# GpSimd's first weight subtractions re-ordered at the turn to the experts, the first rows loaded one stage earlier, and the runs of the first attention written out

**Profile.** How to read it: one execution, slowest core, us unless ns; L and a number is a source line. 1 busy time by engine, 2 the same in 40 slices (tenths; PEclk the granted TensorE clock), 3 DMA queues, 4 the chain that set the end, 5 groups by cost and what they waited for, 6 DMA issues and landing times. The chain is left out here.

```text
span 2906.4 us, 70966 instructions
## 1 busy us (share of the span) xinstructions
PE 2663.2 (92%) x24258; PEld 1841.6 (63%) x24258; DVE 2342.6 (81%) x4825; ACT 2138.6 (74%) x3183; POOL 956.2 (33%) x875
## 2 busy tenths in 40 slices
PE   5879999899999999977989999999999978999998
PEld 2343333333333334435578989888898968999997
DVE  7848989888988888875767777777777767999997
ACT  1269999999999999971057777777777756777775
POOL 1300000000000000000024545444454556999997
PEclk9989999999999999998989999999999988999999
DMA  3279201010101010004100000000000016777775
GB/s 110 80 216 325 53 2 31 3 31 2 31 3 31 2 31 2 2 23 136 35 14 21 26 23 24 24 23 26 22 26 24 23 54 210 222 222 221 221 227 130
DMA packets 169351, 212.95 MB, mean 73 GB/s; under 512 B 15872, under 2 KB 153472, under 8 KB 167040
## 3 DMA queue, kind: packets, MB, share of 16 engines
q1 hardware_dynamic: 154560, 190.32, 21.4%
q0 software_dynamic: 14528, 19.40, 3.2%
HBM read 133.49 MB, written 76.19 MB: 72 GB/s over the span
## 5 line engine op out<-in xcount | busy, mean ns | idle before, releaser
L488 ACT ACTIVATE big<-ps,big 128x1024 f32<-128x1024 f32 x1024 | 1052.5, 1159 | 39.4 <-PE ps L587 36.2
L587 PE MATMUL ps<-big 128*32 128x512 f16 x8192 | 571.5, 381 | 41.3 <-DVE big L519 17.3
L600 PE MATMUL ps<-big 128*32 128x512 f32 x4096 | 537.6, 595 | 46.3 <-ACT big L476 46.0
L587 PEld LDWEIGHTS ps<-big 128*32 128x32 f16 x8192 | 235.9, 97 | 527.0 <-issue 330.6
L543 DVE TENSOR_TENSOR big<-big 128x1024 f32<-128x1024 f32 x320 | 396.5, 1239 | 99.2 <-ACT big L488 78.9
L1033 POOL TENSOR_TENSOR w_parts<-extra,w_parts 128x512 fp32r<-128x512 f32 x256 | 329.7, 1293 | 438.0 <-ACT w_parts L1260 435.7
L545 DVE TENSOR_TENSOR big<-big 128x1024 f32<-128x1024 f32 x320 | 396.3, 1239 | 11.0
L452 POOL COPY big<-big 128x512 f32 (+1 forms) x16 | 22.4, 1400 | 1099.0 <-DVE big L526 1099.0
L1674 POOL TENSOR_TENSOR e_parts<-big,e_parts 128x512 fp32r<-128x512 f32 x228 | 306.8, 1827 | 20.9 <-ACT e_parts L1767 20.9
L1244 ACT ACTIVATE big<-ps 128x512 f32<-128x512 f32 x256 | 149.5, 596 | 213.0 <-PE ps L1095 178.1
L1093 PE MATMUL ps<-v_hi,w_parts 128*128 128x256 f32 x1024 | 305.4, 298 | 0.0
(11 more groups left out here) (208 smaller groups left out, 5924.5 us busy)
## 6 DMA issues: line engine op xcount, KB each, us to landing
big<-w_in SPq DMA_DIRECT2D x78, 1024.0 KB, 8.0
x_slots<-big SPq DMA_DIRECT2D x34, 1040.0 KB, 11.9
big<-qk_scr SPq DMA_DIRECT2D x64, 256.0 KB, 6.4
big<-x_slots SPq DMA_DIRECT2D x39, 260.0 KB, 2.7
qk_scr<-big SPq DMA_DIRECT2D x64, 128.0 KB, 1.9
big<-b_in SPq DMA_DIRECT2D x39, 128.0 KB, 8.3
big<-x_in SPq DMA_DIRECT2D x8, 512.0 KB, 7.6
big<-xT_in SPq DMA_DIRECT2D x4, 1024.0 KB, 10.5
```

The lines of the kernel that those rows point to most:

```text
L488: nc.scalar.activation(probs[:, g % RING_P, 2 * (u % 2):2 * (u % 2) + 2, :], ps[:, at:at + 2, :], ACT.Exp, bias=bound[hb]).then_inc(exp_do ...
L587: last = nc.tensor.matmul(ps[32 * j:32 * j + 32, at + a, :], kst[hb][:, P * k + 32 * j:P * k + 32 * j + 32], qst[hb][:, 2048 * half + 512 ...
L600: last = nc.tensor.matmul(ps[32 * j:32 * j + 32, PS_O, :], vh[hb][:, 4 * r + j, :], probs[:, g % RING_P, j, :], start=(r == 0), stop=(r == ...
```

**Timings so far.**

- median of 3 runs: 2908.96 us (2906.51 to 2909.88)
- the profiled execution: 2908.21 us
- its span, first to last instruction: 2906.4 us
- PE busy: 2663.2 us (92%)
- DVE busy: 2342.6 us (81%)
- ACT busy: 2138.6 us (74%)
- POOL busy: 956.2 us (33%)
- mean granted TensorE clock: 0.979

**Reference program.**

```python
# layer 0: group norm, then attention with 8 heads of 32 channels, l2-normalised q and k
attn = softmax(einsum('bhsd,bhtd->bhst', q, k) * temperature)
x = x + w_proj @ (attn @ v)
# layer 1: attention over 4096 tokens, the 32 best keys of each row
t = t + softmax(top_k(q @ k.T, 32)) @ v_sel          # on layer-normalised t
# layer 1: eight experts, the two best of each token
top_w, top_i = top_k(ln(t) @ Wg + bg, 2)
for e in range(8):
    h = gelu(ln(t) @ W1[e] + b1[e])
    out = out + w_dense[:, e:e+1] * (h @ W2[e] + b2[e])
```

**Patch.** Three things change.

1. `runs` in `attention_0` no longer has a loop: PE, ACT and DVE get all 16 runs written out, with constants where registers stood.
2. `first_slot` on POOL is laid out anew. Pieces 0 and 1 come ahead of the scatter of tile 30; piece 2 behind that scatter and a wait for `norm_ready` of tile 31 (L1450 done); piece 3 behind a wait for `hits_ready` of tile 31; pieces 4 to 7 behind the scatter of tile 31 and a wait for the 16th step of the slot tables (L1558 done).
3. Slot 0's rows and its `b1` are loaded by SP inside `attention_1`, behind a wait for `row_free` (all indirect transfers landed), in place of the first two loads of SP's list in `experts`. Their tiles and semaphores are created earlier for that.

```diff
+        def load_first(sp):
+
+            sp.dma_start(xr[0], x_slots[0:SLOT, :].rearrange("(t p) c -> p t c", p=P)).then_inc(x_loaded[0], 16)
+            sp.dma_start(b1_t[0], b1[0:1, :, :].rearrange("e p h -> (e p) h")).then_inc(b1_loaded[0], 16)
...
     def runs(eng, body):
...
-        body(0, 0, 0, 0)
-        with eng.Fori(0, RUNS // 4 - 1) as i:
-            for k in (1, 2, 3, 4):
-                body(i * 4 + k, i + k // 4, k // 2 % 2, k % 2)
-        for n in range(RUNS - 3, RUNS):
+        for n in range(RUNS):
             body(n, n // 4, n // 2 % 2, n % 2)
...
             for b in range(2):
                 store_tok(TT - 2 + b, b)
+            sp.wait_ge(row_free, 32 * TT)
+            load_first(sp)
...
+            first_slot((0, 1))
             scatter(TT - 2)
-            first_slot(range(HC // 2))
+            pool.wait_ge(norm_ready, TT)
+            first_slot((2,))
+            pool.wait_ge(hits_ready, TT)
+            first_slot((3,))
             row_again(TT - 2)
             scatter(TT - 1)
+            pool.wait_ge(table_step, TABLE_STEPS)
             first_slot(range(HC // 2, HC))
             row_again(TT - 1)
...
-            slot_tables(nc, Chain(dve, table_step), tables, cst, PS_K, owner, slot_expert, slot_base)
+            ch = Chain(dve, table_step)
+            slot_tables(nc, ch, tables, cst, PS_K, owner, slot_expert, slot_base)
+            assert ch.n == TABLE_STEPS
...
-            load_b1(slice(0, 1), 0)
-            load_x(slice(0, 1), 0)
             e = expert(slice(1, 2))
             load_w1(sp, e, 1)
             load_w2(sp, e, 1)
```

More of the change, by code:

```diff
@@ L112, in build @@
         w_hi_ready, w_split, w_split_dve = (ctx.enter_context(nc.semaphore(f"ffn_{n}")) for n in ("w_hi_ready", "w_split", "w_split_dve"))
+        x_loaded, b1_loaded = ([ctx.enter_context(nc.semaphore(f"ffn_{n}_loaded{b}")) for b in range(2)] for n in ("x", "b1"))
+        xr = [big[4][:, 4096 + 1024 * b:4096 + 1024 * b + SQ * ROW].rearrange("p (t c) -> p t c", c=ROW) for b in range(2)]
+        b1_t = [big[4][:, 2048 + HC * b:2048 + HC * b + HC] for b in range(2)]
+        def load_first(sp):
+            sp.dma_start(xr[0], x_slots[0:SLOT, :].rearrange("(t p) c -> p t c", p=P)).then_inc(x_loaded[0], 16)
+            sp.dma_start(b1_t[0], b1[0:1, :, :].rearrange("e p h -> (e p) h")).then_inc(b1_loaded[0], 16)
         def load_w1(sp, e, b):
@@ L128, in build @@
         attention_1(nc, ctx, ps, big, extra, cst, eps, row, gate, q1_scr, tok_scr, q_parts, k_parts, v_parts, w_parts, wg, bg, x_slots, out,
-                    e_parts, weight_part, load_w1, load_w2, w1_loaded, w2_loaded, w_hi_ready, w_split, owner, slot_expert, slot_base)
+                    e_parts, weight_part, load_w1, load_w2, w1_loaded, w2_loaded, w_hi_ready, w_split, owner, slot_expert, slot_base, load_first)
         experts(nc, ctx, ps, big, cst, owner, slot_expert, slot_base, b1, b2, x_slots, out, e_parts, h_parts, x_parts,
-                weight_part, load_w1, load_w2, w1_loaded, w2_loaded, w_hi_ready, w_split, w_split_dve)
+                weight_part, load_w1, load_w2, w1_loaded, w2_loaded, w_hi_ready, w_split, w_split_dve, xr, b1_t, x_loaded, b1_loaded)
 def group_norm_and_qkv(nc, ctx, ps, big, cst, eps, negt, x, wqkvT, t_col, t_row, consts, qk_scr):
@@ L878, in attention_1 @@
 def attention_1(nc, ctx, ps, big, extra, cst, eps, row, gate, q1_scr, tok_scr, q_parts, k_parts, v_parts, w_parts, wg, bg, x_slots, out,
-                e_parts, weight_part, load_w1, load_w2, w1_loaded, w2_loaded, w_hi_ready, w_split, owner, slot_expert, slot_base):
+                e_parts, weight_part, load_w1, load_w2, w1_loaded, w2_loaded, w_hi_ready, w_split, owner, slot_expert, slot_base, load_first):
     ident, ones = cst[:, C_ID:C_ID + P], cst[:, C_ALL:C_ALL + P]
@@ L932, in attention_1 @@
     diff, ratio, both, first = take(1), take(1), take(1), take(1)
-    STATS_STEPS, LN_STEPS, GATE_STEPS, PLACE_STEPS = 1, 2, 7, 5
+    STATS_STEPS, LN_STEPS, GATE_STEPS, PLACE_STEPS, TABLE_STEPS = 1, 2, 7, 5, 16
     PS_N, PS_G, PS_C, PS_K = (ps[:, PS_F, a:b] for a, b in ((P, 3 * P), (8, 8 + NE), (16, 16 + NE), (24, 24 + NE)))
@@ L1561, in experts @@
 def experts(nc, ctx, ps, big, cst, owner, slot_expert, slot_base, b1, b2, x_slots, out, e_parts, h_parts, x_parts,
-            weight_part, load_w1, load_w2, w1_loaded, w2_loaded, w_hi_ready, w_split, w_split_dve):
+            weight_part, load_w1, load_w2, w1_loaded, w2_loaded, w_hi_ready, w_split, w_split_dve, xr, b1_t, x_loaded, b1_loaded):
     WN = KC * HID
@@ L1572, in experts @@
     small = big[4][:, 2048:4096]
-    b1_t = [small[:, HC * b:HC * b + HC] for b in range(2)]
     share = [small[:, 16 + SQ * b:16 + SQ * b + SQ] for b in range(2)]
@@ L1578, in experts @@
     b2_t = [small[:, 64 + C * b:64 + C * b + C] for b in range(2)]
-    xr = [big[4][:, 4096 + 1024 * b:4096 + 1024 * b + SQ * ROW].rearrange("p (t c) -> p t c", c=ROW) for b in range(2)]
     yr = [big[4][:, 6144 + 1024 * b:6144 + 1024 * b + SQ * C].rearrange("p (t c) -> p t c", c=C) for b in range(2)]
@@ L1601, in sem @@
         return ctx.enter_context(nc.semaphore("ffn_" + n))
-    x_loaded, b1_loaded, b2_loaded = ([sem(f"{n}_loaded{b}") for b in range(2)] for n in ("x", "b1", "b2"))
+    b2_loaded = [sem(f"b2_loaded{b}") for b in range(2)]
     x_turned, x_hi_ready, x_split = sem("x_turned"), sem("x_hi_ready"), sem("x_split")
```

**Estimate beforehand.** No engine was taken to bound the whole: ACT bounds the first attention, PE is busiest in the experts. Gains of 6.7 (loop gaps) and 3.0 (turn to experts) make 9.7, from 2908.96 to 2899.3 us, range 2894 to 2905.

**Outcome.** New time over old: 0.9964, so close to no change.

The changed kernel takes 2898.29 us (2897.11 to 2900.07), the kernel before on the same chip 2909.20 us (2906.51 to 2910.35): 10.9 us less, a ratio of 0.9964 (0.9953 to 0.9976). 2899.3 was forecast.

The account below looks back on a forecast made before the run.

Parts of the forecast that it names:

- The runs written out: First attention: two long gaps at the loop's way back, before runs 5 and 9, vanish; 6.7 us gained.
- it has no instruction: First attention, loop joint: PE's 2.39 us standstill was read as lacking an instruction, since no semaphore wait showed.
- The rival of straight code not being supplied: First attention: PE runs out of instructions at each run start, costing 43 us, about 2949 in all; chance 0.06.
- Pieces 0 and 1 ahead of tile 30's scatter: End of second attention: POOL's two added subtractions hold DVE's L1467, delaying tile 31's output by 2.4 us.
- The prediction's own sign of being wrong, L1467 at 1.2 us: Tile 30's route in DVE: L1467 should take 3.7 us; 1.2 us would show the forecast wrong.
- The rival of 0.12: PE's new wait before the last value products: granted clock falls to its lower level, 2.3 us later, 2901.6; chance 0.12.
- Pieces 2 and 3, and the tables: Tile 31 in DVE: L1450 falls from 4.50 to 0.41 us, L1551 from 5.09 to 0.48; both pieces cost nothing.
- Pieces 4 to 7 behind the tables: End of second attention: pieces wait for the tables; POOL's drain follows 5.3 us later, ending the block 0.8 us later.
- its lower bound of 3.97: POOL's drain ending the second attention: shortest time allowed, in us, from the kernel's last block without queued compute.
- Slot 0's rows and bias loaded early: Turn to the experts: loads hidden under POOL's pieces and drain, so PE's first turn starts 3.3 us earlier.
- The 0.3 us for slot 1's weights: Start of the experts: slot 1's first weights land late for ACT, losing 0 to 0.4 us, taken as 0.3.
- a sum of 9.7: Whole kernel: 6.7 us from the first attention plus 3.0 from the turn to the experts; chance 0.56.

Follow-up runs that it names:

- the first profile: The first profiled execution of the changed kernel, with no further edit; it took 2897.11 us.
- the second: The changed kernel run and profiled again without edit, on a chip where the kernel before took 2909.65 us; median 2897.60 us, ratio 0.9961.
- the order alone: The kernel before with only GpSimd's new order of first-slot pieces; 2908.01 us, ratio 0.9993 to the kernel before.
- without the wait: The changed kernel minus GpSimd's wait for the slot tables ahead of pieces 4 to 7; 2896.60 us, ratio 0.9954 to the kernel before.
- the load alone: The kernel before with only slot 0's first rows and bias loaded early, in the attention's stage; 2905.28 us, ratio 0.9984 to the kernel before.
- the other chip: Unedited changed kernel measured again on a chip where the kernel before took 2909.65 us; 2897.60 us, ratio 0.9961.
- without the order, runs and load: The changed kernel with GpSimd's order put back as before, keeping unrolled runs and early load; 2896.18 us, ratio 0.9955 to the kernel before.
- three of the partial ways: The kernel before with the first attention's runs unrolled for TensorE alone, ScalarE alone, or both; ratios 1.0000, 1.0000 and 0.9997 to the kernel before.

**Why the prediction came out as it did.**

- **The runs written out.** 6.7 us forecast, 6.06 measured. The 0.6 between them are some 0.04 us in each of the fourteen spans (69.22 against 69.18), no more than lies between two traces of kernels with a loop (69.17 and 69.21). The time was right, its reading was not whole: "it has no instruction" holds for PE, but ScalarE and VectorE stand at a jump of their own, and had the change unrolled PE alone, as that row suggests, nothing would have been gained. The rival of straight code not being supplied didn't come: no span over 69.3 us between folds.
- **Pieces 0 and 1 ahead of tile 30's scatter.** This is the step that failed. L1467 was to be held over both hand-overs, 2.43 us longer than before; in three traces of the new order it was let in at the first one, after 1.27 us, as before, and in the first profile it was not held at all. The prediction's own sign of being wrong, L1467 at 1.2 us, came. The delay came in another way, one piece at each of up to three steps: 0.3 us in the first profile, 2.1 in the second, in the order alone and without the wait. The size of 2.4 was near by luck, by accident of the phase.
- **The clock.** The rival of 0.12 came in the three traces in which PE waits for the hits: 1.5 us on top of the delay (2.3 forecast for all 24 products; the lower level lasted 3.41 us and covered some 16 of them). In the first profile PE doesn't wait and the clock doesn't fall.
- **Pieces 2 and 3, and the tables.** 0.41 and 0.47 us as forecast; neither piece held a step of consequence.
- **Pieces 4 to 7 behind the tables.** The drain's 5.3 us behind the last piece stood (5.32 in thirteen traces); its lower bound of 3.97 never showed. The block's end was to come 0.8 us later: it came 1.5 earlier in one profile and 1.8 later in the other, by how long tile 30 was delayed and whether the clock fell. By the medians the order costs 1.4 us. That it gains nothing by itself was right.
- **Slot 0's rows and bias loaded early.** 3.3 us forecast beside a drain 0.8 later, so 4.1 for the load itself; 3.92 measured from drain to PE, 4.7 by the medians of the load alone. The 0.3 us for slot 1's weights didn't come: L124 landed after 5.2 us, at 2403.7, just as ACT began to round them. (In the load alone the first rounding was 0.14 us late.)

Against a sum of 9.7 stand 10.9 us by the medians, and with the other chip 12.1. The terms that were off by most were those of the order, and they moved both ways. That the sum came so near is in part luck: without the order, runs and load gained 13.5 us by the medians where their terms make 6.7 + 4.1 - 0.3 = 10.5, and the order took back 1.4 where 0.8 was forecast.

**What to carry to other kernels.**

Where several engines run the same loop, a gap at its jump seen on one of them is no measure of what unrolling that one is worth: look at the loop's branch on each of them, and don't expect a part of the gain from unrolling a part of them (three of the partial ways were run here, and none gained). Work of an engine that holds another out belongs behind a semaphore that says that the other's critical steps are through, not ahead of a transfer that merely has room; and what bounded the end of this block was the drain behind the last work or landing, so move that, not what lies under it.

**What the runs showed of the hardware that was not expected.**

- The jump at the end of a loop's pass held up each engine by itself: 3.6 us in TensorE's branch, 2.6 us without a record on ScalarE, 2.9 on VectorE, against 0.04 to 0.09 on the last pass, which doesn't jump. With only VectorE jumping a joint still lost 2.1 us.
- GpSimd's drain at the end of a block takes 5.3 us even with no work queued (5.28 from its start, behind the landing of the last indirect transfer).
- The same kernel can go two ways by 0.4 us of phase: tile 30's hits came 0.3 us later than before in one execution and 2.1 in another, and the granted clock fell to half there only in the second.
